# Eight dummy products in the place of two between two small products of a fused attention and feed-forward kernel

## The chip, the cores and the metric

The kernel runs on all 8 cores of one Trainium2 chip, two images of a batch of 16 on each core, with nothing exchanged between cores. The metric is device time in microseconds of the slowest core. A profiled execution gives besides, for each core, the span from its first to its last instruction and the clock that was granted to its TensorE.

## The reference

The block has two residual steps over x (16, 256, 16, 16). The second runs over tokens of 256 channels, and its sizes are those of the slots: 8 experts of 128 slots. The change stands in the first step, the deformable attention:

```python
q = einsum('bgihw,goi->bgohw', xg, wq)                    # xg: normed x, cut in patches of 8x8
o = gelu(depthwise_conv(q, off_w1, stride 4) + off_b1)    # 4 keys for each patch and group
offsets = tanh(einsum('bchw,oc->bohw', o, off_w2)) * 4
vgrid = grid + offsets
kv = grid_sample_bilinear(x, vgrid)                       # where the keys are sampled
pos = query_grid - vgrid
bias = sign(pos) * log1p(abs(pos))
bias = relu(bias @ cpb_w1 + cpb_b1)                       # layer 1, for each query and key
bias = relu(bias @ cpb_w2 + cpb_b2)                       # layer 2
bias = bias @ cpb_w3 + cpb_b3                             # layer 3
attn = softmax(q @ k + bias); x = x + out_w @ (attn @ v) + out_b
```

The second step is a soft mixture of experts: logits of tokens against slots, softmax over tokens to dispatch, two feed-forward products with a gelu, softmax over slots to combine.

## The kernel before

The program is written by hand for each engine. The order of the work of an engine is the order of its calls in its block, and between engines there are only semaphores. TensorE's list is at L1507 to L1633: warming products, normalised channels by transposes (L1240), queries (L1249), tokens (L1259), then the offsets, and from L1522 on the sixteen chunks of the bias network, into which the rest of the attention is woven. After that come the split products of the mixture of experts (L1223), image 0 and then image 1.

Each core reads two images and loads one table of small operands in four parts on SP's queue (L292 to L299), of which the early parts decide when TensorE can start on real work.

Around the change the order on TensorE is:

- `tokens(1)` (L1516, products of L1259), then three dummy products (L1517);
- `offsets()` (L1518, product at L1267): the offsets in the layout by group, from `off_act`, which ScalarE's gelu (L920) writes. It raises `grp_ready`, for which ScalarE's tanh (L924) waits. The tanh gives `th_g`, from which VectorE makes the positions (L493, L500, L505, L507), ScalarE their logarithm (L941, behind a load of its table, L889), and VectorE `pos_in` (L541, L546, L550), the input of layer 1;
- two dummy products (L1519): the line of the change;
- `sampling_offsets()` (L1520, products at L1275): the same offsets spread over all the partitions, from `off_exp`, which VectorE writes (L486) as the first thing after the sign of the positions. ScalarE's tanh at L930 reads their result;
- three dummy products (L1521), `layer1(0)` and `layer1(1)` (L1522 and L1523, products at L1328 and L1329), which wait for `pos_in`, one dummy product, and the chunks (L1344 layer 2, L1333 layer 1).

A dummy product is `keep_clock` (L1231 to L1234): the tile `blank` of zeros, 128 columns of it as the stationary operand and 512 as the moving one, written to the last of the four ring banks of PSUM and read by nobody. It waits for no semaphore and raises none:

```python
pe.matmul((ring[RING_BANKS - 1] if bank is None else bank)[:], blank[:, 0:P], blank[:], start=True, stop=True)
```

The ring banks are given out in the order of `RING_USES` (L116): tokens 0, tokens 1, offsets, samples. The last ring bank is so first taken by `samples()` (L1286), after chunk 4.

Of the kernel before, what the change touches and what calls it, by code (L numbers as in the profile page):

```python
# [133 lines left out]
def program(nc, x, small, w1, w2, slot_embeds, out):  # L134

    TERMS = ((0, 0), (1, 0), (0, 1))
    with ExitStack() as scope:
# [148 lines left out]
        with nc.Block() as block:  # L286
# [923 lines left out]
            def _(pe):  # L1210
# [20 lines left out]
                def keep_clock(times, bank=None):  # L1231

                    for _ in range(times):
                        pe.matmul((ring[RING_BANKS - 1] if bank is None else bank)[:], blank[:, 0:P], blank[:], start=True, stop=True)  # L1234
# [28 lines left out]
                def offsets():  # L1263

                    pe.wait_ge(g.for_bias, 16)
                    pe.wait_ge(g.off_act_ready, 1)
                    pe.matmul(ps_grp, col("off_w2_group"), off_act[:], start=True, stop=True).then_inc(g.grp_ready, 1)  # L1267

                def sampling_offsets():

                    pe.wait_ge(g.off_exp_ready, 1)
                    ps = take_bank(pe, "offsets", 0)
                    w = col("off_w2_all").rearrange("p (c m) -> p c m", c=2)
                    for i in range(2):
                        last = pe.matmul(ps[:, tile(i, PJG)], w[:, i], off_exp[:].rearrange("p c g -> p (c g)"),  # L1275
                                         start=True, stop=True)
                    last.then_inc(g.all_ready, 1)
# [238 lines left out]
                tokens(1)  # L1516
                keep_clock(3)  # L1517
                offsets()  # L1518
                keep_clock(2)  # L1519
                sampling_offsets()  # L1520
                keep_clock(3)  # L1521
                layer1(0)  # L1522
# [205 lines left out]
```

## Time and profile before

| what | us |
|---|---|
| median of 3 runs | 199.23 |
| lowest and highest of the 3 | 199.07, 199.47 |
| the profiled execution's own time | 200.0 |
| its span on the slowest core, core 0 | 198.2 |
| spans of the other seven cores | 196.0 to 197.2 |

The span runs from the first to the last instruction of a core; 1.8 us of the profiled execution's own time lie outside it. The page of the profile is that of core 0, the slowest in this execution; the other cores can be read in the trace as well. The chain of waits on core 0 is TensorE for 84% of the span.

### The profile page before, as it was taken

The page shows a single profiled execution, that of the slowest core. Times are in us where ns is not written, and L with a number is a line of the kernel's source. Part 1 is how long each engine was busy: PE and PEld are TensorE (multiplying, and loading weights), DVE is VectorE, ACT ScalarE, POOL GpSimd, SP SyncE. Part 2 cuts the span into 40 slices and gives each one's busy share as a digit, 9 for nine tenths or more (in the row PEclk, how much of TensorE's full clock was granted, in tenths as well). Part 3 has the DMA queues.
Part 4 walks back from the last instruction along what each step waited for, and adds up shares of the span by engine and source line. Part 5 has one row for each costly group of instructions (what it writes and reads, how often), then busy time and mean ns, then how long its engine had stood idle before and what let it go on. Part 6 is the DMA issues. An engine that isn't in the chain of part 4 may idle for free.

```text
span 198.2 us, 2988 instructions; the slowest of 8 cores (196.0 to 198.2 us)
## 1 busy us (share of the span) xinstructions
PE 187.5 (95%) x1101; PEld 151.6 (76%) x1101; DVE 99.6 (50%) x204; ACT 95.0 (48%) x188; POOL 70.2 (35%) x72
## 2 busy tenths in 40 slices
PE   6787999999999999999999998999999999999994
PEld 5555565554667777899889878899899998889994
DVE  2457563678618968494326279078530333121260
ACT  2088794768235896223335164977501233212230
POOL 2231369845400007466324050050630553334500
PEclk9997999999999999999999999999999999999999
DMA  5896000000150000000000000000000000000001
GB/s 121 204 289 232 26 5 2 0 0 0 30 185 0 0 3 0 2 0 3 0 0 2 0 5 0 0 0 3 0 26 30 0 0 0 3 0 0 0 3 53
DMA packets 4350, 6.08 MB, mean 31 GB/s; under 512 B 496, under 2 KB 3696, under 8 KB 4336
## 3 DMA queue, kind: packets, MB, share of 16 engines
q1 hardware_dynamic: 4336, 5.89, 10.3%
q8 instruction: 9, 0.15, 0.3%
q14 instruction: 5, 0.04, 0.1%
HBM read 5.37 MB, written 0.52 MB: 30 GB/s over the span
## 4 chain that ended last, share of the span: by engine, by line
PE 84%; DVE 6%; DMA 4%; issue 2%; ACT 2%; SPq 0%; DVEq 0%; ACTq 0%
PE bank L1223 60%; PE bank L1344 7%; DMA small_operands<-small 4%; PE bank L1355 2%; PE bank L1451 2%; PE bank L1442 2%; PE bank L1432 1%; PE bank L1333 1%; PE bank L1275 1%; PE bank L1389 1%; DVE col_max L671 1%; PE bank L1504 1%; PE bank L1286 1%; ACT dispT L1014 1%; DVE h L472 1%
## 5 line engine op out<-in xcount | busy, mean ns | idle before, releaser
L339 POOL TENSOR_TENSOR hidden_lo<-h_f,hidden_hi 128x512 fp32r<-128x512 f32 x32 | 41.5, 1298 | 87.0 <-DVE hidden_hi L726 87.0
L1053 ACT ACTIVATE h_f<-bank,col_rec 128x512 f32<-128x512 f32 x32 | 21.8, 689 | 53.0 <-PE bank L1223 51.4
L726 DVE CAST hidden_hi<-h_f 128x512 fp32r<-128x512 f32 x32 | 21.8, 683 | 49.1 <-ACT h_f L1053 49.1
L1223 PE MATMUL bank<-comb_hi,hidden_hi 128*128 128x256 f32 x128 | 36.9, 288 | 0.7 <-issue 0.7
L1223 PE MATMUL bank<-comb_lo,hidden_hi 128*128 128x256 f32 x128 | 36.2, 283 | 0.0
L1223 PE MATMUL bank<-comb_hi,hidden_lo 128*128 128x256 f32 x128 | 36.2, 282 | 0.0
L1223 PE MATMUL bank<-z_hi,disp_hi 128*128 128x512 f32 x64 | 25.8, 403 | 0.4 <-issue 0.4
L1223 PEld LDWEIGHTS bank<-comb_hi,hidden_hi 128*128 128x128 f32 x128 | 24.4, 191 | 1.1 <-POOL hidden_lo L339 0.9
L1223 PE MATMUL bank<-z_lo,disp_hi 128*128 128x512 f32 x64 | 25.2, 393 | 0.0
L1223 PE MATMUL bank<-z_hi,disp_lo 128*128 128x512 f32 x64 | 25.2, 393 | 0.0
L1223 PEld LDWEIGHTS bank<-comb_hi,hidden_lo 128*128 128x128 f32 x128 | 24.5, 191 | 0.2
L1223 PEld LDWEIGHTS bank<-comb_lo,hidden_hi 128*128 128x128 f32 x128 | 24.5, 191 | 0.0
L1344 PE MATMUL bank<-h,small_operands 128*128 128x512 f32 x32 | 16.9, 610 | 0.1
L1223 PEld LDWEIGHTS bank<-z_hi,disp_hi 128*128 128x128 f32 x64 | 12.0, 188 | 3.2 <-issue 0.8
L574 DVE TENSOR_SCALAR h<-bank,b_col 128x512 f32<-128x512 f32 x14 | 10.4, 749 | 7.6 <-PE bank L1344 6.0
L1223 PEld LDWEIGHTS bank<-z_lo,disp_hi 128*128 128x128 f32 x64 | 12.0, 187 | 2.8
L1223 PEld LDWEIGHTS bank<-z_hi,disp_lo 128*128 128x128 f32 x64 | 12.1, 188 | 2.2
L955 ACT ACTIVATE h<-bank,small_operands 128x512 f32<-128x512 f32 x16 | 10.8, 684 | 3.0 <-PE bank L1333 1.7
L1234 PE MATMUL bank<-blank 128*128 128x512 f32 x25 | 10.2, 560 | 1.5 <-POOL blank L396 1.5
L1333 PE MATMUL bank<-disp_hi,cpb_w 128*128 128x512 f32 x14 | 11.1, 795 | 0.0
L1014 ACT ACTIVATE dispT<-bank,col_neg 128x256 f32<-128x256 f32 x16 | 7.4, 475 | 5.1 <-DVE col_neg L674 5.1
L1344 PEld LDWEIGHTS bank<-h,small_operands 128*128 128x128 f32 x32 | 5.2, 189 | 5.1 <-ACT h L955 3.4
(166 smaller groups left out, 346.7 us busy)
## 6 DMA issues: line engine op xcount, KB each, us to landing
w_in<-w SPq DMA_DIRECT2D x2, 1024.0 KB, 11.3
logits<-slot_embeds SPq DMA_DIRECT2D x1, 1024.0 KB, 15.2
small_operands<-small SPq DMA_DIRECT2D x1, 539.5 KB, 8.8
small_operands<-small SPq DMA_DIRECT2D x1, 521.5 KB, 8.8
xs<-x SPq DMA_DIRECT2D x2, 256.0 KB, 3.9
out<-xs SPq DMA_DIRECT2D x4, 128.0 KB, 1.7
small_operands<-small SPq DMA_DIRECT2D x1, 385.0 KB, 15.7
small_operands<-small SPq DMA_DIRECT2D x1, 212.5 KB, 7.1
```

The lines of the kernel that those rows point to most:

```text
L339: pool.tensor_tensor(lo, h_f[:, i % 2], hi.bitcast(F32), ALU.subtract).then_inc(g.h_lo_ready, 1)
L574: dve.tensor_scalar(h2[:, n % H2_BUFS], ps_h2[n % 2], b2_col[:], 0.0, ALU.add, ALU.max).then_inc(g.h2_dve_ready, 1)
L726: dve.tensor_copy(h_p[s % 2][0][:, fh * BANK:(fh + 1) * BANK], h_f[:, i % 2]).then_inc(g.h_hi_ready, 1)
L955: act.activation(h1[:, n % 2], ps_pre[n % 2], ACT.Relu, bias=col("cpb_b1")).then_inc(g.h1_ready, 1)
L1014: act.activation(dispT[:, slot], ring_bank("logitT", p, k)[:, e * TOK:(e + 1) * TOK], ACT.Exp, bias=col_neg[:, slot:slot + 1], accum_out=c ...
L1053: act.activation(h_f[:, i % 2], ring_bank("up", p, i)[:], ACT.Gelu, scale=col_rec[:, p, i // 2:i // 2 + 1])\
L1223: last = pe.matmul(ps, stationary[u], moving[v], start=first and i == 0 and j == 0, stop=final and i == len(steps) - 1 and j == len(TERMS) ...
L1234: pe.matmul((ring[RING_BANKS - 1] if bank is None else bank)[:], blank[:, 0:P], blank[:], start=True, stop=True)
L1333: pe.matmul(ps_pre[n % 2], w, pos_all[:, i], start=True, stop=True).then_inc(g.pre1_ready, 1)
L1344: pe.matmul(ps, col("cpb_w2"), h1[:, n % 2], start=True, stop=True).then_inc(g.h2_ps_ready, 1)
L1355: last = pe.matmul(ps[pair * BLOCK:(pair + 1) * BLOCK], w3_pair[:], h2[:, (PAIRS * t + pair) % H2_BUFS], start=True, stop=True)
L1442: last = pe.transpose(ps[:, tile(e)], dispT[:, 4 * half + e, tile(t)], ident)
```

## The change

At L1519 `keep_clock` is called for eight products in the place of two. Each core so issues six more pairs of a weight load and a product between `offsets()` and `sampling_offsets()`. Nothing else is edited.

```diff
@@ -1516,7 +1516,7 @@
                 tokens(1)
                 keep_clock(3)
                 offsets()
-                keep_clock(2)
+                keep_clock(8)
                 sampling_offsets()
                 keep_clock(3)
                 layer1(0)
```

## Rows read from the trace of the kernel before

**Rows 1.** The page: its span, the granted clock in 40 slices, and the chain by engine.
```profile
span 198.2 us, 2988 instructions; the slowest of 8 cores (196.0 to 198.2 us)
...
PEclk9997999999999999999999999999999999999999
...
PE 84%; DVE 6%; DMA 4%; issue 2%; ACT 2%; SPq 0%; DVEq 0%; ACTq 0%
```

**Rows 2.** Spans and mean granted clock of the cores.
```profile
core 0: 198.2 us, clock 0.991
...
core 4: 196.3 us, clock 1.000
core 5: 197.2 us, clock 0.999
core 6: 197.1 us, clock 1.000
core 7: 196.9 us, clock 0.999
```

**Rows 3.** Timeline of TensorE on core 0: start, length, line, operands, count, idle before.
```profile
14.47 0.38 PE L1267 MATMUL bank<-off_act,small_operands 128*128 128x32 f32 x2 [0.55 <-ACT off_act L920]
14.69 0.71 PE L1234 MATMUL bank<-blank 128*128 128x512 f32 x2
16.82 1.97 PE L1275 MATMUL bank<-off_exp,small_operands 128*128 128x256 f32 x4 [1.42 <-DVE off_exp L486]
18.23 1.84 PE L1234 MATMUL bank<-blank 128*128 128x512 f32 x3
19.86 0.63 PE L1328 MATMUL bank<-pos_in,cpb_w 128*128 128x512 f32 x1
...
20.99 0.39 PE L1234 MATMUL bank<-blank 128*128 128x512 f32 x1
```

**Rows 4.** The same timeline on core 5.
```profile
14.53 0.38 PE L1267 MATMUL bank<-off_act,small_operands 128*128 128x32 f32 x2 [0.55 <-ACT off_act L920]
14.74 0.70 PE L1234 MATMUL bank<-blank 128*128 128x512 f32 x2
16.88 1.13 PE L1275 MATMUL bank<-off_exp,small_operands 128*128 128x256 f32 x4 [1.44 <-DVE off_exp L486]
17.66 1.06 PE L1234 MATMUL bank<-blank 128*128 128x512 f32 x3
19.14 0.46 PE L1328 MATMUL bank<-pos_in,cpb_w 128*128 128x512 f32 x1 [0.42 <-DVE pos_in L550]
...
20.09 0.39 PE L1234 MATMUL bank<-blank 128*128 128x512 f32 x1
```

**Rows 5.** Stretches on core 0: length, busy us by engine, granted clock, DMA share, GB/s.
```profile
16.60:16.80 0.20, 0.00 (x0) 0.00 (x0) 0.17 (x1) 0.20 (x2) 0.00 (x0) 1.00 0.76 241
...
17.00:17.20 0.20, 0.20 (x1) 0.20 (x2) 0.20 (x1) 0.18 (x2) 0.00 (x0) 0.50 0.74 231
...
20.40:20.60 0.20, 0.20 (x3) 0.17 (x2) 0.20 (x1) 0.00 (x0) 0.20 (x1) 1.00 0.20 82
```

**Rows 6.** Timeline of all engines on core 0: two steps of VectorE.
```profile
16.35 0.42 DVE L486 TENSOR_TENSOR off_exp<-off_act,small_operands 128x256 f32<-128x256 f32 x1
...
18.05 0.89 DVE L550 SCALAR_TENSOR_TENSOR pos_in<-xn_ch,small_operands,pos_in 64x256 fp32r<-64x256 f32 x2
```

**Rows 7.** The chain of waits on core 5: start, length, work.
```profile
18.51 0.50 DVE pos_in L550
```

**Rows 8.** The first two, and all three, dummy products at L1517 on core 0.
```profile
12.98 0.71 PE L1234 MATMUL bank<-blank 128*128 128x512 f32 x2
...
12.98 0.94 PE L1234 MATMUL bank<-blank 128*128 128x512 f32 x3
```

**Rows 9.** The offsets product on core 4 and on core 7, from their timelines.
```profile
13.69 0.38 PE L1267 MATMUL bank<-off_act,small_operands 128*128 128x32 f32 x2 [0.55 <-ACT off_act L920]
...
13.95 0.38 PE L1267 MATMUL bank<-off_act,small_operands 128*128 128x32 f32 x2 [0.55 <-ACT off_act L920]
```

## The prediction

> **What bounds the kernel now.** I read the page first [rows 1]. TensorE carries 84% of the chain, so what delays its work early in the program is handed on to the end. The row of the granted clock has one slice that stands out, the fourth, at 0.7 where the others read 0.9 or more. Then the list of the cores [rows 2]: core 0 is the slowest, at 198.2 us, and its mean clock is 0.991 where the others show 0.999 or 1.000. The last question is whether these two facts are one.
>
> They are. In short stretches of core 0 [rows 5] the granted clock is 1.00 until 16.8, 0.50 from 17.0 on, and 1.00 again at 20.4; these are its two levels, 2.4 and 1.2 GHz. What the engine did before the fall is in its timeline [rows 3]. It sat idle for 0.55 us, ran the offsets product and the two dummy products of the changed line (14.47 to 15.40), and sat idle for another 1.42 us until VectorE had written `off_exp`. The fall came 0.2 us into the next products.
>
> What the low level costs is read against core 5 [rows 4], whose idle stretches are the same (0.55 and 1.44 us) and whose clock did not fall. From the start of the offsets product to the last dummy product (L1524) core 0 takes 20.99 - 14.47 = 6.52 us, and core 5 takes 20.09 - 14.53 = 5.56 us. The difference is **0.96 us**. It is still there at the end. From the offsets product to the end of the span it is 183.73 us on core 0, against 182.67 on core 5, 182.61 on core 4 and 182.95 on core 7 [rows 2, 9]. Without the fall core 0 would have ended at 198.2 - 0.96 = 197.24 us, level with core 5 at 197.2.
>
> On a core whose clock holds, TensorE is not what the stretch waits for. Layer 1 waits 0.42 us for `pos_in` [rows 4], which VectorE ends at 19.01 [rows 7], at the end of a chain (tanh, a table load, a logarithm) that starts from the offsets product and not from the dummy products.
>
> **The change, term by term.** Six weight loads and six products are added on each core, nothing is removed, and no wait is added.
>
> *Their length.* The third of three dummy products adds 0.94 - 0.71 = 0.23 us [rows 8]. Six more add 6 x 0.23 = 1.38 us at the high level. On core 0 the eight would end at 14.69 + 0.71 + 1.38 = 16.78 us, where the next product starts at 16.82 in any case [rows 3]. On core 5 it is 14.74 + 0.70 + 1.38 = 16.82 against 16.88 [rows 4]. That product starts when `off_exp` is there: VectorE ends it at 16.77 on core 0 [rows 6]. So the cost is 0: the cover is the wait for `off_exp`. The margin is 0.04 to 0.06 us by these ends, and more in truth, since the next product starts before the record of the one ahead of it ends (14.69 against 14.85).
>
> The Trainium skill, in "TensorE: Matmul & The Clock Gate", section "Wait — 56ns, not 53.3ns?", gives 215.7 ns from start to start for 512 columns at the high level; by it the eight would end on core 0 at 14.69 + 0.71 + 6 x 0.216 = 16.70 us, an estimate, and the term stays 0. The trace's 0.23 us is a little longer.
>
> *If the cover is too short.* Behind `sampling_offsets()` stand three dummy products and layer 1, which has 0.42 us of slack to `pos_in`. ScalarE's tanh also reads the result of `sampling_offsets()`. An overrun of up to 0.42 us therefore moves layer 1 by nothing. The bounds of this term are 0 and, for an overrun at the low level, the price in the second rival.
>
> *The bank.* The dummy products write the last ring bank. Its first user is `samples()`, behind chunk 4 on the same engine: 0. *Queues.* No DMA, VectorE or ScalarE instruction is added or moved, and the products signal nobody. `grp_ready` is raised by the offsets product, ahead of them. 0.
>
> *What the filled gap gives.* On a core whose clock would have fallen here, the wait of 1.42 us becomes products, and only the 0.55 us ahead of `offsets()` stay idle. The low level gave 0.96 us away: `pos_in` was ready at 18.94 on core 0 [rows 6], and layer 1 could have begun some 0.13 us later, as on core 5, at 19.07, where it began at 19.86. That is 0.79 us, and the rest is the slower products of layer 1 itself. The gain on such a core lies between 0 (it falls all the same) and 0.96; I take 0.96, as the idle 0.55 us ahead of the offsets product passed without a fall on core 0 and on core 5, and that is all that is left. On any other core it is 0.
>
> *The sum.* For the profiled execution it is 200.0 - 0.96 = 199.04 us, bounded by core 5 all but exactly (197.2 + 1.8 = 199.0). The median of the runs shown, 199.23, is 0.77 us under the profiled execution's own time, and the lowest, 199.07, lies on the sum without a fall. So I read the three timed runs as executions in which no fall lifted the slowest core by its whole 0.96. **The median then has little to win: 0 to 0.2 us. I forecast 199.1 us**, between 199.04 and 199.23.
>
> The fall struck one core in eight, by rows. The same skill page says that the activity window is free-running and does not reset when a kernel starts (section "What's actually happening"); by it the same gap is caught on some cores and in some executions only, which fits one core of eight here.
>
> **How much could the falls weigh.** Four cores stand within 0.4 us of the undisturbed slowest: 0 (197.24), 5, 6 and 7. A fall on one of them lifts the time by 0.62 us (core 7: 196.9 + 0.96 - 197.24) to 0.96 (core 0). On a core at 196.3 it lifts it by 0.02. With one chance in eight for each of the four, an execution has one in 1 - (7/8)^4 = 41% of cases. A median hides what happens in under half of the cases. The point from which it no longer does is a chance of 16% per core.
>
> **Rivals.**
>
> *First: the falls are common.* If a core falls in more than 16% of executions, the median before holds one, and the change takes 0.4 to 0.6 us off it: 198.6 to 198.8 us. For it: 12.5% is one observation and not far from 16%, and the highest of the runs, 199.47, may hold a partial lift. Against it: three runs within 0.4 us, none near 200.0. Chance 0.20.
>
> *Second, the slower side: the eight run at the low level.* If a core's clock has fallen already in the idle 0.55 us ahead of `offsets()`, a dummy product takes up to 2 x 0.23 = 0.46 us, the low level being half the high one (the three at L1521 took 1.84 us on core 0 and 1.06 on core 5 [rows 3, 4]). Eight then take 3.7 us from 14.69, until 18.4, and `sampling_offsets()`, which could begin at 16.82, begins 1.6 us late. The slack of 0.42 ahead of layer 1 takes its part, and 1.2 us are left: 199.23 + 1.2 = 200.4 us, if the clock is high again behind them. It decides from 0.32 us per product: the gap of 16.82 - 14.69 = 2.13 us and the slack of 0.42, shared by 8. Against it: no core shows a low clock at the offsets product, and the same idle stretch lay ahead of it on cores 0, 4, 5 and 7 [rows 3, 4, 9]. Chance 0.05.
>
> *Third: the change does not do what it says.* The fall owes nothing to the gap of 1.42 us, or the activity of the eight is not what holds the clock, as zeros times zeros. Core 0 would fall again, the profiled execution would take 200.0 and the median 199.23. For it: seven cores had the same gap and no fall. Against it: nothing else in rows 3 comes before the fall. Chance 0.05.
>
> **How the numbers follow.** The forecast (hidden, with a rare fall taken away) has 0.70. A measurement of this kernel can tell about 0.2%, which is 0.4 us. The forecast's own range is 198.8 to 199.5: the forecast less 0.3, for a median before that holds part of a lift, and the highest run shown. Faster by over 0.2% takes the first rival and a tail of the forecast: 0.20 + 0.03 = 0.23. Slower takes the second rival and 0.01 more: 0.06. The same: 0.71. The range of 8 in 10 leaves out the second rival and reaches down to the first: 198.6 to 199.6.
>
> **What would show each step right or wrong.** In the profile of the changed kernel eight products of L1234 stand behind L1267, ending about 2.1 us after the first begins, and the idle time before L1275, 1.42 us now, is gone or under 0.2 us. On every core L1275 starts 2.35 us after L1267, as now, and layer 1 still waits about 0.4 us for `pos_in`. The granted clock is 1.00 on every core from 14 to 21 us. From the offsets product to the end of the span it is 182.6 to 183.0 us on all eight cores. I am wrong if a core still shows 0.50 in that stretch, if layer 1 starts without a wait because the dummy products ran over, or if the median falls by more than 0.4 us, which would say that the falls were in most executions.

## The result and the profile after

The changed kernel takes 198.88 us, the median of 22 runs, against 199.44 us for the kernel before in as many. The ratio is 0.9972, with a 95% interval of 0.9959 to 0.9985: 0.28% faster, 0.56 us. One execution after, of 217.87 us, in which the four cores of one die had a mean clock of 0.83 to 0.95, is left out of the ratio, and such executions are left out of all ratios and counts of cores below. The profiled execution took 198.64 us.

The list of the cores after, which answers to [rows 2]:

```profile
core 0: 196.5 us, clock 1.000
...
core 3: 195.9 us, clock 1.000
core 4: 196.9 us, clock 1.000
...
core 7: 196.8 us, clock 1.000
```

No core shows 0.991 any more; all eight read 1.000. From the offsets product to the end of the span they take 182.56 to 182.72 us. TensorE's timeline on core 4, the slowest now, in the columns of [rows 3]:

```profile
14.18 0.38 PE L1267 MATMUL bank<-off_act,small_operands 128*128 128x32 f32 x2 [0.55 <-ACT off_act L920]
14.39 2.09 PE L1234 MATMUL bank<-blank 128*128 128x512 f32 x8
16.53 1.13 PE L1275 MATMUL bank<-off_exp,small_operands 128*128 128x256 f32 x4
17.31 1.04 PE L1234 MATMUL bank<-blank 128*128 128x512 f32 x3
18.79 0.46 PE L1328 MATMUL bank<-pos_in,cpb_w 128*128 128x512 f32 x1 [0.43 <-DVE pos_in L550]
...
19.74 0.39 PE L1234 MATMUL bank<-blank 128*128 128x512 f32 x1
```

The eight dummy products end at 16.48 and the sampling offsets start at 16.53. The idle stretch of 1.42 us is gone from the row of L1275, and nothing behind it has moved. From the start of L1267 to L1275 it is 2.35 us, as in [rows 3, 4]; to layer 1 it is 4.61 us, with the wait for `pos_in` of 0.43 us still there; to the last dummy product it is 5.56 us, core 5's figure before. Six more products took 2.09 - 0.71 = 1.38 us, 0.23 each. VectorE's timeline on the same core shows the work that covers them:

```profile
16.06 0.42 DVE L486 TENSOR_TENSOR off_exp<-off_act,small_operands 128x256 f32<-128x256 f32 x1
...
17.75 0.89 DVE L550 SCALAR_TENSOR_TENSOR pos_in<-xn_ch,small_operands,pos_in 64x256 fp32r<-64x256 f32 x2
```

`off_exp` is there at 16.48, and `pos_in` at 18.64, 0.15 us ahead of layer 1. TensorE starts on both at the same distance from the offsets product as an undisturbed core did before.

### The profile page after: what moved, and what is told of

It is laid out like the page before. It is cut to its first block, busy times and chain, and to the rows that moved or that the text cites. A ratio compares the mean times of both kernels' runs of the same rounds, so it can differ in the third digit from the quotient of the medians.

```text
span 196.9 us, 3000 instructions; the slowest of 8 cores (195.6 to 196.9 us)
## 1 busy us (share of the span) xinstructions
PE 188.0 (96%) x1107; PEld 151.7 (77%) x1107; DVE 99.9 (51%) x204; ACT 94.9 (48%) x188; POOL 70.3 (36%) x72
## 4 chain that ended last, share of the span: by engine, by line
PE 83%; DVE 6%; DMA 3%; ACT 3%; issue 2%; SPq 0%; DVEq 0%; ACTq 0%
PE bank L1223 61%; PE bank L1344 7%; DMA small_operands<-small 3%; PE bank L1355 2%; PE bank L1451 2%; PE bank L1442 2%; PE bank L1432 1%; PE bank L1333 1%; PE bank L1389 1%; DVE col_max L671 1%; PE bank L1504 1%; PE bank L1286 1%; ACT dispT L1014 1%; DVE h L472 1%; PE bank L1364 1%
## 5 line engine op out<-in xcount | busy, mean ns | idle before, releaser
L1234 PE MATMUL bank<-blank 128*128 128x512 f32 x31 | 11.3, 517 | 1.5 <-POOL blank L396 1.5
L1234 PEld LDWEIGHTS bank<-blank 128*128 128x128 f32 x31 | 7.7, 257 | 3.3 <-POOL blank L396 1.5
```

## The experiments

Not only a profile but each of the runs below lists the mean granted clock of every core. A core whose clock fell once in this stretch reads 0.989 to 0.991 there, one whose clock held through it reads 0.998 or more, so falls can be counted over many executions. "Fallen" below means a mean of 0.995 or less. The first four kernels ran beside the kernel before on one chip, the next four on another; each group shares one set of its executions. The expectations name their theories: A says that what counts is how little TensorE does in the whole stretch from the tokens to the sampling offsets, A2 that one long gap is what counts, B that the fall of the first profile was an accident.

**No dummy product.**

```diff
                 offsets()
-                keep_clock(2)
+                keep_clock(0)
                 sampling_offsets()
```

> No dummy product between the offsets product and the sampling offsets, in the place of two. Theory A (the idle stretch around these products lets the clock fall, 0.96 us each time it strikes a late core): falls get more frequent than in the kernel before, several cores of eight in a profiled execution show a mean clock near 0.991, and the median rises by 0.2 to 0.6 us against before. Theory B (the gain of the changed kernel comes from elsewhere, for example from the arrival of the loads, and the fall on core 0 was an accident of one execution): within 0.2 us of before, and no more falls than one core in eight.

Measured: ratio 1.0021 (1.0006 to 1.0037). 73 of 96 cores had fallen, against 118 of 272 of the kernel before beside it. Both move as theory A says; the time rises by 0.21%, 0.4 us, in the middle of its span of 0.2 to 0.6 us. Theory B, an accident of one execution, is out: the kernel before has at least one fallen core in each of those 34 executions, and in 31 of them the slowest core was a fallen one.

**Four.** The same line with `keep_clock(4)`.

> Four dummy products in the place of two; 0.46 us of the idle 1.42 us is filled. Theory A: if the clock reacts to how much of the stretch is busy, four take away a part or all of the falls; the median lies between before and the changed kernel, 0.2 to 0.56 us under before. Theory A2 (only a filled gap helps): like before, within 0.1 us. Theory B: like before as well, but the changed kernel's gain would then not repeat for any count.

Measured: 11 of 96 fallen, ratio 0.9993 (0.9978 to 1.0007). The falls went down from 43% to 11% of the cores, which speaks for theory A against A2. The time did not show it: the ratio is near 1, and a gain of 0.2 us, the least that I had put, would be 0.9990, inside the interval; one of 0.56 us (0.9972) is outside it. The falls left explain most of that: 9 of the 12 executions still had a fallen core, and in 8 it was the slowest one. A count of falls is the sharper instrument here. On the slowest core of the profiled execution one of these falls can be read:

```profile
13.99 1.17 PE L1234 MATMUL bank<-blank 128*128 128x512 f32 x4
16.12 1.74 PE L1275 MATMUL bank<-off_exp,small_operands 128*128 128x256 f32 x4 [0.97 <-DVE off_exp L486]
17.31 1.84 PE L1234 MATMUL bank<-blank 128*128 128x512 f32 x3
18.95 0.63 PE L1328 MATMUL bank<-pos_in,cpb_w 128*128 128x512 f32 x1
```

An idle stretch of 0.97 us was left, and the products behind it are again nearly as long as in [rows 3].

**Two more ahead of the offsets product.**

```diff
-                keep_clock(3)
+                keep_clock(5)
                 offsets()
                 keep_clock(2)
```

> The changed line stays at two; instead five dummy products stand ahead of the offsets product where three stood, filling 0.46 us of the idle 0.55 us there. Theory A (total activity of the stretch counts, not which gap is filled): falls become as rare as with four dummy products behind it (the same 0.46 us of filling), time 0.2 to 0.5 us under before. Theory A2 (the 1.42 us gap itself must be broken): falls stay as frequent as before and the time is within 0.2 us of before. The two added products end at 13.92 + 0.46 = 14.38 on core 0, ahead of the offsets product at 14.47, so they cost nothing directly.

Measured: 15 of 96 fallen, ratio 0.9987 (0.9970 to 1.0005). The idle gap of 1.42 us stood as before, yet the falls went from 43% to 16%, close to the 11% of four products behind. The same two products do nearly the same on either side, and 11 and 15 of 96 are too close to rank. So the long gap is not the cause by itself; it is a part of a stretch that is too empty. The time leans to faster but does not exclude no change.

**Twelve.** The line of the change with `keep_clock(12)`.

> Twelve dummy products in the place of two. They end 10 x 0.23 = 2.3 us behind the first two, 0.9 us past the point where the sampling offsets could begin. With 0.42 us of slack ahead of layer 1, layer 1 begins 0.25 to 0.5 us later on every core (part of the overrun is taken by the overlap of a product's record with the next). Theory A: no falls, but 0.25 to 0.5 us slower than the changed kernel, so within 0.3 us of before. If the overrun were hidden altogether, the time would be the changed kernel's, 198.9 us.

Measured: no fallen core of 96, ratio 0.9976 (0.9964 to 0.9987). It is not slower than eight. TensorE's timeline on the slowest core:

```profile
14.20 0.38 PE L1267 MATMUL bank<-off_act,small_operands 128*128 128x32 f32 x2 [0.55 <-ACT off_act L920]
14.41 3.00 PE L1234 MATMUL bank<-blank 128*128 128x512 f32 x12
17.25 1.02 PE L1275 MATMUL bank<-off_exp,small_operands 128*128 128x256 f32 x4
17.92 1.04 PE L1234 MATMUL bank<-blank 128*128 128x512 f32 x3
18.81 0.46 PE L1328 MATMUL bank<-pos_in,cpb_w 128*128 128x512 f32 x1
```

The sampling offsets start 17.25 - 14.20 = 3.05 us behind the offsets product, 0.70 us later than with eight. Layer 1 starts 4.61 us behind it, as with eight, but without a wait: the slack is used up. It was about 0.70 us and not the 0.42 of [rows 4], and the delay of layer 1 that I had expected did not come. Two things make up the difference. The idle time that a row shows is counted from the end of the last record, and layer 1 here starts 18.96 - 18.81 = 0.15 us ahead of that end. And the next group starts 17.92 - 17.25 = 0.67 us behind L1275, against 17.31 - 16.53 = 0.78 with eight.

**Eight, on the second chip.** The changed kernel itself.

> The changed kernel again, beside the other counts on one chip. Theory A: no core with a mean clock at or under 0.995 in any execution, and the time 0.4 to 0.6 us under before. If the comparison on record was luck, the ratio is within 0.1% of 1.

Measured: ratio 0.9967 (0.9952 to 0.9981), 198.48 us, no fallen core of 96. Beside it 115 of 256 cores of the kernel before had fallen.

**Six.** `keep_clock(6)`.

> Six dummy products in the place of two. Four left a fall on 11 of 96 cores and eight none on 168. Theory A, with the share of falls going down with each product: 0 to 5 of 96 cores fall, and the time is within 0.15 us of the changed kernel's. If eight matter because they fill the gap without a rest (the gap would have 0.5 us left here), the falls stay near those of four, about one core in nine, and the time lies 0.1 to 0.3 us over the changed kernel's.

Measured: ratio 0.9971 (0.9957 to 0.9986), 198.46 us, no fallen core of 96, with 0.50 us of idle time left ahead of L1275 on the slowest core. It is the same as eight within the intervals; a gap filled without a rest is not needed.

**Sixteen.** `keep_clock(16)`.

> Sixteen dummy products. Twelve began the sampling offsets 0.7 us later than eight and layer 1 not at all later (4.61 us behind the offsets product in both). Four more products are 0.94 us. If twelve used the whole slack, layer 1 begins 0.9 us later on every core and the time is 0.9 us over the changed kernel's, about 0.4 us over before; no falls. If some slack was left, it is less by that much. If the overrun were hidden for another reason than slack, there is no change against the changed kernel.

Measured: ratio 1.0020 (1.0006 to 1.0034), 199.60 us, no fallen core of 88. The two ends of the stretch on the slowest core:

```profile
13.96 0.38 PE L1267 MATMUL bank<-off_act,small_operands 128*128 128x32 f32 x2 [0.54 <-ACT off_act L920]
14.18 3.92 PE L1234 MATMUL bank<-blank 128*128 128x512 f32 x16
17.94 1.03 PE L1275 MATMUL bank<-off_exp,small_operands 128*128 128x256 f32 x4
...
19.50 0.38 PE L1328 MATMUL bank<-pos_in,cpb_w 128*128 128x512 f32 x1
```

The sampling offsets begin 3.98 us behind the offsets product, 1.63 us later than with eight, and layer 1 5.54 us behind it, 0.93 us later. The difference is 0.70 us again, the slack. The seven other cores give the same to 0.02 us. The mean span of all cores is 197.10 us against 196.13 with eight: 0.97 us, so a delay of layer 1 reaches the end whole.

**Eight, without the three ahead.**

```diff
-                keep_clock(3)
                 offsets()
                 keep_clock(8)
```

> The changed kernel's eight products stay, but the three ahead of the offsets product are taken away, so that the idle stretch ahead of it grows from 0.55 us to about 1.2 us. Theory A (how little TensorE does in the whole stretch from the tokens to the sampling offsets): the stretch is now about as empty as with six to seven products, and 0 to 5 of 96 cores fall. Theory A2 (any gap of about 1.2 us lets cores fall, wherever it is): falls on 20 to 40 of 96 cores, as in the kernel before, and the time near that of before.

Measured: ratio 0.9972 (0.9956 to 0.9987), no fallen core of 88. On one of the two slowest cores:

```profile
14.14 0.38 PE L1267 MATMUL bank<-off_act,small_operands 128*128 128x32 f32 x2 [1.25 <-ACT off_act L920]
14.36 2.09 PE L1234 MATMUL bank<-blank 128*128 128x512 f32 x8
```

The idle time ahead of the offsets product was 1.25 us, and 1.46 us on core 4, as long as the 1.42 us of the kernel before and longer than the 0.97 us with which four products still left falls. A gap of that length alone does not bring a fall. Theory A2, in the form that any such gap lets cores fall wherever it is, is out.

**The kernel before, twice more**, for profiles of all eight cores.

> The kernel before, unchanged, for a second profile of all eight cores. Theory A, with 43% of cores falling in the executions beside the first experiments: two to five of the eight cores show a mean clock at or under 0.995. Each fall lasts 3.4 us as on core 0 of the first profile, but what it costs depends on when it starts: 0.96 us where it starts with the sampling offsets, down to nothing where it starts in the idle stretch long before them or after layer 1 has begun; the mean is 0.56 us by the spans of cores with and without a fall. If every fall cost 0.96 us, the stretch from the offsets product to the last dummy product would read 6.5 us on each fallen core.

> The same kernel once more, for a third sample of eight cores: again two to five falls, on other cores and at other moments than in the sample before if the moment is not tied to the program's start.

Measured: two fallen cores in the first, six in the second, one more than I had put. The list of the cores of the second:

```profile
core 0: 196.5 us, clock 0.991
core 1: 196.4 us, clock 0.998
core 2: 196.8 us, clock 0.991
core 3: 197.0 us, clock 0.991
core 4: 196.7 us, clock 0.990
core 5: 195.7 us, clock 1.000
core 6: 196.1 us, clock 0.991
core 7: 196.9 us, clock 0.990
```

Short stretches of core 3, the slowest, in the columns of [rows 5]:

```profile
15.40:15.80 0.40, 0.12 (x1) 0.13 (x2) 0.22 (x1) 0.40 (x3) 0.00 (x0) 1.00 0.81 218
15.80:16.20 0.40, 0.40 (x2) 0.31 (x3) 0.40 (x1) 0.38 (x2) 0.00 (x0) 0.52 0.97 282
19.20:19.60 0.40, 0.40 (x3) 0.38 (x2) 0.30 (x1) 0.00 (x0) 0.40 (x1) 0.96 0.30 123
```

The fall on core 3 came at 15.82, a little into the second stretch, 2.49 us behind its offsets product. On the eight fallen cores of the two profiles it came between 2.1 and 3.2 us behind it, so it is not tied to one instruction. My expectation that the later or earlier ones would cost nothing was wrong: to the last dummy product (L1524) the eight took 6.38 to 6.52 us, where a core that had not fallen took 5.56 or 5.57.

## Why the prediction came out as it did

**Right: the mechanism on a single core, but for one point.** The fall comes from how little TensorE does in this stretch, the products remove it, and a fall costs 0.82 to 0.96 us up to L1524 on the eight cores just named. What I had said of the place was too narrow: I laid the fall to the gap of 1.42 us, and two products on the other side of the offsets product took nearly as many falls away with that gap untouched. The changed kernel has no fallen core in 168 cores of 21 executions on record.

**Right: the cost of the eight.** They end just under the wait for `off_exp`, at 0.23 us each, and move nothing. The Trainium skill, in "TensorE: Matmul & The Clock Gate", section "Wait — 56ns, not 53.3ns?", gives 215.7 ns from start to start; the trace's 0.23 us lies about 0.01 us above it, as it did before.

**Wrong: how often the clock falls, and with it the likeliest case.** The step "The fall struck one core in eight, by rows" took one execution for the rule. Counted over 66 executions of the kernel before on two chips it is 233 of 528 cores, 44%. Every one of the 66 had a fallen core; only five had exactly one. I had worked out the point from which a median shows it, 16% per core, and 44% lies far past it. So the first rival, to which I gave 0.20, describes what happened, and "the same", to which I gave 0.71, did not come: the measured 0.28% is past the 0.2% that I had set, and the interval excludes no change. The sign that I had named for it, a median lower by more than 0.4 us, is there: 199.44 to 198.88. The time itself lies only 0.2 us under the forecast, and that is luck: I took 0.1 us off 199.23, the median of three runs, where the change takes 0.56 off 199.44, the median of 22.

**Wrong: reading the three runs as free of falls.** The sum without a fall, 199.04 us, happened to lie on the lowest run, 199.07. But that sum was made from a core that had started late: core 0's offsets product began at 14.47 us, where the last profile of the kernel before has it between 12.8 and 13.7 us on all eight cores, and the one ahead of that between 12.8 and 14.5. When the work of a core starts moves a single time by more than a fall does: without a fall the stretch from the offsets product to the end varies by 0.4 us only (182.56 to 182.99 on 71 profiled cores with up to twelve products), yet the 21 executions of the changed kernel, none with a fall, lie between 198.45 and 199.83 us. So a time of 199.07 says nothing of falls. The clocks of the three runs are not on record; since each of the 66 executions counted had a fallen core, they most likely had one too. Medians without falls are 198.5 to 198.9 us (six, eight and twelve products).

**The size.** The gain is 0.56 us where a fall costs a core more. On the 17 fallen cores that I read in the profiles of the kernel before and of the kernels with none, four, and five ahead, the stretch from the offsets product to the end of the span is 183.48 us on average; on the 31 cores of the same profiles that did not fall it is 182.70 (182.57 to 182.95). That is 0.78 us a fall, so some of the 0.90 us lost on average by L1524 is given back later; where, I did not follow. And the metric is the largest of eight spans. An estimate: if 0.78 us is added, with a chance of 45% each, to the eight core spans of every execution with eight products on the second chip, the median comes to 199.08 us, from 198.48. The kernel before measured 199.16 there. The same on the executions of the comparison above gives 199.42 from 198.88, and 199.44 was measured. The falls account for the gain, to 0.1 us. What this estimate leaves out is that a fall does not strike all cores alike: in the 66 executions the fallen cores end only 0.59 us later on average than the others of their execution, so by these spans they start some 0.2 us earlier; why stays open.

**Mis-sized: the slack behind the eight.** I put it at 0.42 us, from the idle time in the row of layer 1. Twelve and sixteen products show 0.70. I had counted the overlap of one product with the next for the eight, and not for this slack. The second rival's point of decision would by that be (2.13 + 0.70) / 8 = 0.35 us per product and not 0.32. It did not come to pass: no core of any profile had a low clock at the dummy products of the changed line.

**The third rival** is out as I had put it: core 0 would have fallen again, and zeros times zeros hold the clock, with a fall on 0 of 168 cores. What is left of its first half is that the gap of 1.42 us alone is not the cause.

## What to carry to other kernels

A state that strikes cores by chance has a frequency, and one profile can't give it: count it over all cores of all executions at hand before working out what a median will do. On a metric that is the slowest of eight cores, an event that hits two cores in five hits the metric nearly always, and even at one core in nine it was still there in 9 of 12 executions. Dummy products are free as long as the real work that they delay has slack; here anything from six to twelve gave the whole gain, and sixteen gave all of it back and more.

## What the runs showed of the hardware

The share of fallen cores against what was put into the stretch:

| dummy products ahead / behind the offsets product | fallen cores | ratio to before |
|---|---|---|
| 3 / 0 | 73 of 96 | 1.0021 |
| 3 / 2 (before) | 233 of 528 | 1 |
| 5 / 2 | 15 of 96 | 0.9987 |
| 3 / 4 | 11 of 96 | 0.9993 |
| 3 / 6 | 0 of 96 | 0.9971 |
| 0 / 8 | 0 of 88 | 0.9972 |
| 3 / 8 (after; both series) | 0 of 264 | 0.9972, 0.9967 |
| 3 / 12 | 0 of 96 | 0.9976 |
| 3 / 16 | 0 of 88 | 1.0020 |

I had not expected that the clock falls from 2.4 to 1.2 GHz without any single long rest: the longest idle time ahead of the fall read with four products was 0.97 us, while rests of 1.25 and 1.46 us passed without one when eight stood behind them. Nor that the same program on the same chip has one fallen core in one execution and seven in another. The Trainium skill says in "TensorE: Matmul & The Clock Gate", section "What's actually happening", that the activity window is free-running; falls at 2.1 to 3.2 us behind the same instruction, in the two later profiles of the kernel before, agree with that.
